# Early loads and statistics for the second group of a graph and expert layer

### What is the reference?

```python
x = x + layernorm(x) @ W            # W: 256 x 256, W[src, dst] = edge_weight, of edges with both ends below 256
xn = layernorm(layernorm(x)) * gamma + beta
logits = xn @ Wr + br               # 8 experts
top_vals, top_idx = top_k(logits, 2); w = softmax(top_vals)
for e in range(8):
    h = gelu(xn @ W1[e] + b1[e])    # 256 -> 512
    y += (h @ W2[e] + b2[e]) * w_full[..., e, None]
x = x + y
```

### What was edited?

Four things change. Group 1's x rows are loaded right behind group 0's, not after `table` is ready. To make room, the one-hot tiles get memory of their own, and two scratch tiles (`table_id`, `counted`) move. Twelve of the 26 steps of group 1's statistics (`x_scales(1, 1)`: seven statistics, seven aggregations, one addition of eps, eleven of the reciprocal root, then the shift) are made in the product loop, two behind each of the last six pairs of one-hots; the rest stays in group 0. TensorE reads the value that its branch needs after four of the eight products, not after the last.

```diff
-        table_id = arena_x[:, XG:XG + KD * D].rearrange("p (k d) -> p k d", k=KD)
-        hot_s = [arena_x[:, XG + (2 + i) * D:XG + (3 + i) * D] for i in range(2)]
-        hot_d = [arena_x[:, XG + (4 + i) * D:XG + (5 + i) * D] for i in range(2)]
+        table_id = stage_more.rearrange("p (k d) -> p k d", k=KD)
+        hot = front("hot", [P, 4 * D], F32)
+        hot_s = [hot[:, i * D:(i + 1) * D] for i in range(2)]
+        hot_d = [hot[:, (2 + i) * D:(3 + i) * D] for i in range(2)]
...
-        counted = arena_x[:, XG:XG + ECT]
+        counted = arena_x[:, 2 * XG:2 * XG + ECT]
...
             sp.wait_ge(block_turned, EBLK)
-            for h in range(2):
-                load_x(0, 0, h)
-
-            sp.wait_ge(table_ready, 1)
-            for h in range(2):
-                load_x(1, 1, h)
+            for b in range(2):
+                for h in range(2):
+                    load_x(b, b, h)
...
-            def product(turn_no, column):
-
-                for j in range(PICK):
+            def product(turn_no, column, lo=0, hi=PICK):
+
+                for j in range(lo, hi):
...
-            product(0, 0)
+            product(0, 0, 0, PICK // 2)
             pe.wait_ge(n_max_ready, 1)
             most = pe.value_load(n_max[0:1, 0:1], min_val=0, max_val=ECT)
+            product(0, 0, PICK // 2, PICK)
...
-            def pick_round(r, start, spare=None):
+            def pick_round(r, start, spare=None, ahead=None):
...
                         for _ in spare:
                             pass
+                    elif j > 1:
+                        for _ in range(2):
+                            next(ahead, None)
...
-            first_round = edge_before + pick_round(0, edge_before, x_scales(0, 0, first=True))
+            scales_1 = x_scales(1, 1)
+            first_round = edge_before + pick_round(0, edge_before, x_scales(0, 0, first=True), scales_1)
...
-                scales = iter(()) if last else x_scales(g + 1, 1 - b, loads)
+                scales = iter(()) if last else scales_1 if first else x_scales(g + 1, 1 - b, loads)
```

### What does the profiler show before the change?

The page is one execution under the profiler, slowest core; times in us unless marked ns, Lnnn a source line. Parts: engine busy times, 40 slices in busy tenths (PEclk is TensorE's granted clock), DMA queues, the critical chain, the costliest instruction groups (busy, mean ns, idle before and its releaser), DMA issues. The chain is left out here.

```text
span 1030.5 us, 25462 instructions
## 1 busy us (share of the span) xinstructions
PE 902.1 (88%) x6852; PEld 864.3 (84%) x6853; DVE 738.3 (72%) x2300; ACT 635.6 (62%) x1325; POOL 608.7 (59%) x463
## 2 busy tenths in 40 slices
PE   4658898989874189999999999999999999999991
PEld 3547777777763189999999999999999999999991
DVE  6767999999856257777777777777777777777760
ACT  2726666666651157667766677667776677766760
POOL 4131777777777614585656565656655655656553
PEclk9689898989875589999999999999999999999996
DMA  6034767777654644565545554555545554555542
GB/s 184 1 108 106 244 214 235 216 238 220 200 191 160 199 112 74 83 107 83 87 82 90 91 85 78 87 86 93 87 82 82 94 91 77 87 84 96 87 62 31
DMA packets 96200, 121.46 MB, mean 118 GB/s; under 512 B 15240, under 2 KB 73776, under 8 KB 96028
## 3 DMA queue, kind: packets, MB, share of 16 engines
q0 software_dynamic: 39904, 53.56, 30.5%
q1 hardware_dynamic: 55944, 66.55, 22.8%
q10 hardware_dynamic: 308, 0.85, 0.3%
HBM read 51.93 MB, written 68.98 MB: 117 GB/s over the span
## 5 line engine op out<-in xcount | busy, mean ns | idle before, releaser
L588 POOL DMA_INDIRECT out_dram<-ysb,yid x210 | 385.9, 1837 | 278.9 <-ACT ysb L1461 125.2
L783 PE MATMUL psum<-xh,w1s 128*128 128x256 f32 x1680 | 308.7, 284 | 0.0
L783 PEld LDWEIGHTS psum<-xh,w1s 128*128 128x128 f32 x1680 | 256.2, 189 | 0.0
L572 POOL DMA_INDIRECT slots<-arena_z,pos x196 | 197.6, 1008 | 91.6 <-issue 57.9
L796 PE MATMUL psum<-w2l,hh 128*128 x840 | 237.0, 282 | 0.0
L796 PE MATMUL psum<-w2h,hl 128*128 x840 | 236.9, 282 | 0.0
L796 PE MATMUL psum<-w2h,hh 128*128 x840 | 236.2, 281 | 0.0
L783 PE MATMUL psum<-xl,w1s 128*128 128x256 f32 x840 | 234.3, 279 | 0.0
L1247 DVE TENSOR_TENSOR hl<-hact,hh 128x512 fp32r<-128x512 f32 x210 | 145.8, 694 | 86.2 <-ACT hh L1305 85.8
L1305 ACT ACTIVATE xh<-psum 128x512 fp32r<-128x512 f32 x105 | 62.8, 598 | 200.6 <-PE psum L770 200.6
L1444 ACT ACTIVATE hact<-psum,b1T 128x256 f32<-128x256 f32 x420 | 174.8, 467 | 12.8 <-PE psum L783 2.8
(11 more groups left out here) (189 smaller groups left out, 1086.2 us busy)
## 6 DMA issues: line engine op xcount, KB each, us to landing
zin<-slots SPq DMA_DIRECT2D x105, 260.0 KB
arena_x<-in_x_dram SPq DMA_DIRECT2D x14, 512.0 KB, 5.3
out_dram<-arena_s SPq DMA_DIRECT2D x14, 512.0 KB
arena_x<-in_x_dram SPq DMA_DIRECT2D x13, 384.0 KB, 4.7
out_dram<-arena_s SPq DMA_DIRECT2D x13, 384.0 KB
stage_all<-in_L_ffn_W_dram SPq DMA_DIRECT2D x19, 256.0 KB, 3.1
out_dram<-ysb,yid POOLq DMA_INDIRECT x210, 4.3
slots<-arena_z,pos POOLq DMA_INDIRECT x196
```

The costliest lines, as they stand in the source:

```text
L572: pool.indirect_dma_start(slots[:, :], bass.IndirectOffsetOnAxis(ap=pos[b][0:n, k, s:s + 1], axis=0), zg[b][0:n, s, :], None).then_inc(sen ...
L588: pool.indirect_dma_start(out[:, :], bass.IndirectOffsetOnAxis(ap=yid[u % MB][:, n:n + 1], axis=0), ysb[u % YB][:, n, :], None, compute_op ...
L783: last = nc.tensor.matmul(bank[2 + 2 * b + q][:, m * PAIR:(m + 1) * PAIR], w1s[b][:, w, k, hb * P:(hb + 1) * P], xs[b][:, k * PAIR:(k + 1) ...
```

### What were the times without the change?

| | before |
|---|---|
| times of the runs | 1033.24, 1032.13, 1032.91 us |
| span of the profiled execution | 1030.5 us |
| PE busy | 902.1 us (88%) |
| DVE busy | 738.3 us (72%) |
| ACT busy | 635.6 us (62%) |
| POOL busy | 608.7 us (59%) |

### What was predicted before the run?

VectorE was taken to pace the front part, with all behind, up to GpSimd's back-to-back sends, hanging on group 1's normalising. 4.1 us won less 0.6 lost gave 3.5 us, so 1029.4 us, range 1027.3 to 1031.8.

### Did it help?

About level: a run takes 0.2% less time than it did.

The changed kernel takes 1030.74 us (median of 20 runs, 1029.05 to 1033.07) against 1032.19 us for the kernel before (20 runs, 1029.88 to 1036.67): ratio 0.998, 95% interval 0.9972 to 0.9988. That is 2.1 us faster (0.002 x 1032.19), with an interval of 1.2 to 2.9 us. The 3.5 us that were forecast lie outside the interval; the time lies inside the stated range.

What follows compares the result with a forecast made beforehand.

Steps and rivals of the forecast that it cites:

- The move shortens the chain to group 1's shift by 4.1 us: VectorE in group 0: twelve steps removed save 2.8 us, and the shift coming ahead of other steps saves 1.3 us more.
- The loop grows by 0.6 us: Product loop: two statistics fit a 1.16 us wait for TensorE, but later gaps are shorter, delaying the table 0.6 us.
- The early load and the branch value bring nothing: Group 1's load was not waited for; group 0's stage opens with VectorE's own release after 1.72 us of issue: no gain.
- An earlier first send arrives at the end nearly whole: GpSimd's row sends run back to back from 99.66 to 355.74 and the expert stage waits for the last.
- The strongest way to slower: Value load and statistics stall the product loop, six times 0.68 us, TensorE's clock low: about 1034.5 us; slower by over 0.2%: 0.07.

Runs made afterwards that it cites:

- a second comparison: The changed kernel run again unaltered, for a second trace, against the kernel before on one chip: 1029.83 us (12 runs), ratio 0.9987 (0.9976 to 0.9998).

### Why was the prediction right in its direction and too large in its size?

The main cause of the gain is that twelve statistics steps of group 1 left VectorE's chain in group 0 for the gaps of the product loop, in which VectorE makes one-hot tiles and TensorE multiplies them into the table. With these steps put back, and the early load, the moved scratch and the early branch value kept, the kernel took 1031.68 us, 0.9997 of the kernel before (0.9986 to 1.0008); with them moved it took 1030.74 us, 0.998 (0.9972 to 0.9988), and 0.9987 (0.9976 to 0.9998) in a second comparison; with four steps in each gap instead of two it took 1028.21 us, 0.9963 (0.995 to 0.9976). Neighbouring intervals touch or overlap; those of no step moved and of four in each gap lie apart.

On the chain to group 1 the gain came out smaller than forecast because steps that moved forward had to wait for GpSimd: of the 4.1 us of that term 1.7 to 2.9 were lost. Part of the time's nearness to the forecast 1029.4 us is luck: the forecast was counted from 1032.91 us, and the kernel before came to 1032.19 over 20 runs. The forecast gave 0.70 to a gain of over 0.2% and 0.23 to one within 0.2%; the ratio lies on that border and doesn't decide between them.

Point by point:

- *The move shortens the chain to group 1's shift by 4.1 us.* This is the term that was mis-sized. The shift, the last of group 1's statistics steps, releases the normalising of group 1. From group 0's second add to the shift the kernel before took 8.78 us. With GpSimd's subtractions begun only behind group 0's own statistics it took 4.71 with the steps moved, and the changed kernel with the steps put back took 8.77: 4.06 us, the forecast amount. But the changed kernel took 6.37 us in one trace and 7.64 in another, so only 2.4 and 1.1 us arrived. The 1.7 and 2.9 us in between went to small VectorE steps that stood behind GpSimd's eight subtractions for the expert weights: 0.89 and 1.11 us for two of them in one trace, 1.08, 1.19 and 1.18 us for three in the other, against 0.17 us for each with the subtractions begun later. In the kernel before, the subtractions ended at 67.47, ahead of the first small step at 67.79, and the large statistics that stood there before ran beside GpSimd at 0.34 us each (its rows stand behind this list). Moving those away brought the small steps forward into GpSimd's time. The forecast asked what the move takes away and not what then runs beside what.
- *The loop grows by 0.6 us.* Without the statistics the loop took 13.15 and 13.88 us, at a granted clock of 0.88 and 0.64 in 46 to 52 us; with two in each gap it took 13.75, 14.08 and 14.13, at 0.93, 0.79 and 0.72. Between traces of nearest clocks that is 0.6 and 0.25 us more, so the term fits but is known no closer. One reading behind it was off: the first two statistics go behind the third pair of one-hots, so they don't use the gap of 1.16 us ahead of that pair, which stays, but the one of 0.97 ahead of the fourth, which shrinks to 0.31.
- *The early load and the branch value bring nothing.* The kernel that kept both and put the statistics back shows no gain beyond its interval, and the 1.7 us of issue ahead of group 0, which the early branch value might have shortened, are 1.71 with it and were 1.72 without.
- *An earlier first send arrives at the end nearly whole.* From the first send to the first load of slots all six traces took 258.5 to 259.6 us, whether the first send left at 94.01 or at 99.67. From there to the end five of them took 670.5 to 671.3, and the one with the statistics put back 673.4. What is won at the first send is therefore held as far as the slots. What is won at the shift need not reach the first send: with the same program that stretch took 28.5 us in one trace and 30.6 in the other.
- *The strongest way to slower, a loop that stalls with TensorE at the low clock,* did not happen: the loop took 13.75 and 14.08 us against 13.88.

The kernel before, from group 0's second add to group 1's shift:

```profile
62.48 0.69 DVE L1135 TENSOR_TENSOR arena_s<-psum,arena_x 128x512 f32<-128x512 f32 x1 [1.69 <-PE psum L698]
...
66.21 1.26 POOL L548 TENSOR_TENSOR w<-stage_all,w 128x512 fp32r<-128x512 f32 x1
...
67.79 0.17 DVE L891 TENSOR_SCALAR var_u<-mv 128x7 f32<-128x7 f32 x1
...
71.26 0.15 DVE L875 SCALAR_TENSOR_TENSOR shift<-mv,rs 128x7 f32<-128x7 f32 x1
```

With what arrived of the 4.1 us, less 0.6 for the loop, the sum is 2.4 - 0.6 = 1.8 us in one trace and 1.1 - 0.6 = 0.5 in the other; the intervals of the time are 1.2 to 2.9 us and 0.2 to 2.5. That the sizes agree is no proof, as stretches that the change leaves alone moved by as much: in the first trace table to second add was 1.7 us longer than in the kernel before and shift to first send 2.2 us, and from the first one-hot to the slots it took 316.36 us against 315.81.

That GpSimd costs the shift 1.7 to 2.9 us is shown. That the whole of it could be had in time is not: with the subtractions later the kernel took 1029.17 us, 0.9979 (0.9969 to 0.9989), which can't be told from 0.9987 (0.9976 to 0.9998) for the changed kernel on the same chip. One place where it went is known: in its trace the subtractions held up two small steps of group 2's statistics instead, 0.78 and 1.12 us against 0.17, and about 1.4 us were given back there.

### What carries over to other kernels?

When work is moved off a chain, look up what every other engine does in the time into which the remaining work slides; here the steps that moved forward met GpSimd's subtractions and lost 1.7 to 2.9 of 4.1 us. Putting the other engine's work off moves the meeting and need not end it: begun later, the same subtractions held up the next group's steps for about 1.4 us. Where the profile of one execution differs by microseconds ahead of the first changed instruction, compare distances between events in several traces, not the times at which they stand. If a back-to-back stream sets the end, its first item is the thing to bring forward.

### What did the runs show of the hardware?

VectorE's small steps waited for GpSimd's subtractions: while subtractions of two 128x512 operands ran (one each 1.23 us), a step of 7 elements a partition took up to 1.19 us instead of 0.17 and ended within 0.06 us of a subtraction's end. In the kernel before, statistics over 256 elements ran beside them at 0.34 us. The Trainium skill, "SBUF — State Buffer" (the on-chip memory of the tiles), section "Who interferes with whom", states that a VectorE instruction with two SBUF inputs contends with a GpSimd instruction that reads SBUF, that one in a two-port mode (which tensor_scalar can enter) contends too, the later of the two blocking fully, and that one with at most one SBUF input outside those modes does not. The traces agree: tensor_tensor and scalar_tensor_tensor with two SBUF inputs took 1.16 to 1.18 us, tensor_scalar 0.78 to 1.19, and the statistics, with one input, were not held up. Whether the tensor_scalar steps ran in a two-port mode no trace shows.

TensorE's granted clock made as large a difference as the change. These are two stages of the changed kernel's first trace, then TensorE's first work for group 1's rows (columns of the stages: stretch, its length, PE busy (count), granted clock, DMA share, GB/s):

```profile
58.00:60.00 2.00, 2.00 (x9) 0.50 0.00 0
72.00:76.00 4.00, 3.95 (x12) 0.50 0.24 85
69.76 1.11 PE L683 MATMUL psum<-ident,arena_x 128*128 128x128 f32 x4 [5.17 <-ACT arena_x L1354]
```

of its second trace:

```profile
58.00:60.00 2.00, 2.00 (x14) 1.00 0.00 0
72.00:76.00 4.00, 3.04 (x10) 0.52 0.43 127
70.68 1.11 PE L683 MATMUL psum<-ident,arena_x 128*128 128x128 f32 x4 [6.44 <-ACT arena_x L1354]
```

and of the kernel with four statistics steps in each gap instead of two:

```profile
58.00:60.00 2.00, 2.00 (x6) 0.59 0.01 4
72.00:76.00 4.00, 3.79 (x23) 1.00 0.30 96
68.75 0.66 PE L683 MATMUL psum<-ident,arena_x 128*128 128x128 f32 x4 [2.15 <-ACT arena_x L1354]
```

At 0.50 TensorE has its lower level, 1.2 GHz, at 1.00 the full one, 2.4 GHz; a figure between is a stretch with both. The same program had the lower level at 58 to 60 us in one trace and the full one in the other, and the stretch from the table (`gap`) to group 0's second add took 6.84 and 5.17 us. TensorE stood idle 5.17 and 6.44 us for group 1's first rows in these two traces and took 1.11 us for their first four products, with the lower level granted in most of 72 to 76 us; with four steps it stood idle 2.15 us, took 0.66 us for them, had the full level in 72 to 76 us, and the stretch from group 1's shift to GpSimd's first send took 26.60 us, against 30.64 and 28.46. The level in this stage alone doesn't set that stretch: the kernel before had 0.50 in 72 to 76 us, after 7.55 us of idle time, and took 28.40. The Trainium skill, "TensorE: Matmul & The Clock Gate", section "What's actually happening", calls the number of matmuls at the low clock variable from run to run; the two traces of one program, at 0.50 and 1.00 in 58 to 60 us, agree.
